# Layer-1 units of 1, 1, 1, 1, 2, 2 tiles in place of 1, 1, 2, 2, 2 in a CIN recommendation tower

**Profiler page.** The page is one execution under the profiler, slowest core; times in us unless marked ns, Lnnn a source line. Parts: engine busy times, 40 slices in busy tenths (PEclk is TensorE's granted clock), DMA queues, the critical chain, the costliest instruction groups (busy, mean ns, idle before and its releaser), DMA issues.

```text
span 105.3 us, 1630 instructions; the slowest of 8 cores (102.2 to 105.3 us)
## 1 busy us (share of the span) xinstructions
PE 98.3 (93%) x459; PEld 75.5 (72%) x459; DVE 66.4 (63%) x213; ACT 59.2 (56%) x196; POOL 72.8 (69%) x71
## 2 busy tenths in 40 slices
PE   5999999999997719999999999999999999999991
PEld 4788796547664217667688887888888888888990
DVE  1004176474999239849898568988748897778111
ACT  3100114437697923279835697894588788886110
POOL 0277405778999998969989668785846889896000
PEclk9999999999999999999999999999999999999999
DMA  0883599911256512383111799400000000000000
GB/s 7 173 213 51 119 227 237 369 45 12 20 22 183 172 23 19 37 219 126 12 22 52 203 217 179 131 8 0 3 6 0 0 3 0 0 0 0 0 6 0
DMA packets 10460, 8.21 MB, mean 78 GB/s; under 512 B 4193, under 2 KB 8986, under 8 KB 10451
## 3 DMA queue, kind: packets, MB, share of 16 engines
q1 hardware_dynamic: 8909, 7.08, 27.9%
q0 software_dynamic: 672, 0.17, 3.3%
q10 hardware_dynamic: 870, 0.86, 3.2%
HBM read 7.91 MB, written 0.20 MB: 77 GB/s over the span
## 4 chain that ended last, share of the span: by engine, by line
PE 61%; DMA 24%; POOL 6%; issue 3%; SPq 2%; ACT 1%; DVE 1%; DVEq 0%
PE x_ps L411 9%; DMA far<-x_scratch 8%; PE ya L442 7%; PE ya L443 7%; PE ya L447 7%; PE yv L442 6%; PE yv L443 6%; PE yv L447 6%; POOL rows L330 6%; DMA rows<-table,ids_sb 6%; DMA w<-w_t 4%; PE x_bank L452 4%; DMA ids_in_sb<-ids_base 3%; DMA x_scratch<-rows 2%; PE yv L494 2%
## 5 line engine op out<-in xcount | busy, mean ns | idle before, releaser
L595 ACT ACTIVATE prod<-ya,x 128x128 f32<-128x128 f32 x160 | 45.9, 376 | 19.0 <-PE ya L447 9.6
L691 DVE SCALAR_TENSOR_TENSOR vacc<-yv,x,vacc 128x128 f32<-128x128 f32 x136 | 38.7, 344 | 9.4 <-PE yv L447 7.0
L351 POOL TENSOR_TENSOR pacc<-pacc,prod 128x512 f32<-128x512 f32 x23 | 29.6, 1288 | 6.5 <-ACT prod L595 4.7
L330 POOL DMA_INDIRECT rows<-table,ids_sb x21 | 24.2, 1153 | 9.5 <-ACT x_held L580 5.0
L411 PE MATMUL x_ps<-far,w1s 120*128 120x256 f32 (+1 forms) x70 | 15.8, 340 | 2.9 <-DVE far L660 2.9
L411 PEld LDWEIGHTS x_ps<-far,w1s 120*128 120x128 f32 x70 | 11.4, 190 | 7.6 <-DVE far L660 4.0
L442 PE MATMUL ya<-w_hi,x_hi 128*128 128x512 f32 x32 | 14.3, 447 | 0.0
L442 PE MATMUL yv<-w_hi,x_hi 128*128 128x512 f32 (+1 forms) x32 | 13.9, 433 | 0.0
L443 PE MATMUL ya<-w_lo,x_hi 128*128 128x512 f32 x32 | 12.6, 392 | 0.0
L447 PE MATMUL ya<-w_hi,x_lo 128*128 128x512 f32 x32 | 12.5, 391 | 0.0
L443 PE MATMUL yv<-w_lo,x_hi 128*128 128x512 f32 (+1 forms) x32 | 12.2, 382 | 0.0
(11 more groups left out here) (76 smaller groups left out, 101.0 us busy)
## 6 DMA issues: line engine op xcount, KB each, us to landing
far<-x_scratch SPq DMA_DIRECT2D x9, 280.0 KB
w<-w_t SPq DMA_DIRECT2D x9, 256.0 KB, 6.1
wt<-w_top SPq DMA_DIRECT2D x2, 512.0 KB
w<-w_both ACTq DMA_DIRECT2D x1, 480.0 KB, 6.2
w<-w_both ACTq DMA_DIRECT2D x1, 360.0 KB, 8.5
near<-x_scratch SPq DMA_DIRECT2D x3, 120.0 KB
rows<-table,ids_sb POOLq DMA_INDIRECT x21, 3.7
w<-w_t SPq DMA_DIRECT2D x1, 192.0 KB, 7.1
```

The lines of the kernel that those rows point to most:

```text
L330: nc.gpsimd.indirect_dma_start(out=rows[u][0:n, j * D:(j + 1) * D], out_offset=None, in_=table, in_offset=bass.IndirectOffsetOnAxis(ap=ids ...
L351: nc.gpsimd.tensor_tensor(out, out, pr[:, j + 1, :], ALU.add).then_inc(added, 1)
L595: last = nc.scalar.activation(prod[:, tile % PROD_BUFS, k, j * S:(j + 1) * S], bank[:, j * S:(j + 1) * S], ACT.Copy, scale=x0_scalar(tile, ...
L691: nc.vector.scalar_tensor_tensor(out=half, in0=bank[:, j * S:(j + 1) * S], scalar=x0_scalar(tile, GM * g + j), in1=half, op0=ALU.mult, op1 ...
```

**Old kernel.**

| what | value |
|---|---|
| time, median of 3 (lowest to highest) | 107.79 us (107.38 to 109.6) |
| the profiled execution's own time | 107.09 us |
| its span, slowest core (all cores) | 105.3 us (102.2 to 105.3) |
| TensorE matmul busy | 98.3 us (93%) |
| VectorE busy | 66.4 us (63%) |
| ScalarE busy | 59.2 us (56%) |
| GpSimd busy | 72.8 us (69%) |

**Computes.**

```python
e = jnp.stack([tbl_f[ids[:, f]] for f in range(39)], axis=1)        # [512, 39, 16]
def _cin_layer(x0, xk, W, b):
    return relu(jnp.einsum('bhd,bmd,shm->bsd', xk, x0, W) + b[None, :, None])
x1 = _cin_layer(e, e, W1, b1)                                       # 128 channels
x2 = _cin_layer(e, x1, W2, b2)                                      # 128 channels
z = concatenate([x1.sum(-1), x2.sum(-1)], axis=-1)
h = relu(concatenate([z, dense_ctx], axis=1) @ W_top1 + b_top1)
y = relu(h @ W_top2 + b_top2) @ W_top3
```

**Change tried.**

`UNIT_TILES` becomes (1, 1, 1, 1, 2, 2): six units, tile 2 and tile 3 each a unit. Unit 2 needs 3 gathers, unit 3 needs 3, units 4 and 5 five each, 22 in all where there were 21. Those of unit 2 stand in GpSimd's pause as before; those of unit 3 stand behind adds of tile 0, of unit 4 behind adds of tile 1, of unit 5 behind adds of tile 2. The tables of positions get an entry for each step to the next unit; the last unit's stay as they were.

```diff
-UNIT_TILES = (1, 1, 2, 2, 2)
+UNIT_TILES = (1, 1, 1, 1, 2, 2)
...
-    T_AT = [3, 3, 1, 1]
-    NEAR_AT = [None, 2, 0, 0]
-    X0_AT = [4, 5, 4, 4]
-    PAIRS_AT = [[4] * KT, [3, 3, 3, 3, 5, 5, 5], [1, 2, 4, 5, 7, 8, 9], [1, 2, 4, 5, 7, 8, 9]]
-    L1_AT = [[5, 5, 5, 6, 6, 6, 6], [5, 5, 6, 6, 7, 7, 8]] + [[6, 7, 8, 10, 11, 12, 13]] * 2
-    RELU_AT = [7, 8, 14, 14]
-    LO_AT = [8, 8, 15, 15]
+    T_AT = [3, 3, 1, 1, 1]
+    NEAR_AT = [None, 2, 0, 0, 0]
+    X0_AT = [4, 5, 4, 4, 4]
+    PAIRS_AT = [[4] * KT, [3, 3, 3, 3, 5, 5, 5], [2, 2, 3, 3, 4, 5, 6], [1, 2, 3, 4, 4, 5, 6], [1, 2, 4, 5, 7, 8, 9]]
+    L1_AT = [[5, 5, 5, 6, 6, 6, 6], [5, 5, 6, 6, 7, 7, 8], [4, 4, 5, 5, 6, 7, 7], [3, 4, 5, 5, 6, 7, 7],
+             [6, 7, 8, 10, 11, 12, 13]]
+    RELU_AT = [7, 8, 8, 8, 14]
+    LO_AT = [8, 8, 8, 8, 15]
...
-    LATE_GATHERS = [(2, 1, 1, 1, 0, 0)] * 2
+    LATE_GATHERS = [(1, 1, 1, 0, 0, 0), (2, 1, 1, 1, 0, 0), (2, 1, 1, 1, 0, 0)]
```

**Forecast.** The prediction took TensorE to bound the kernel from tile 0 on. It added 3.4 us at `sum_tile(2)`, the won 3 us counted, and 1.5 us in tile 4 to 107.8, about 112.7 us, range 109.0 to 116.0.

**Effect.** Slower: a run takes 8.3% more time than it did.

The kernel after takes 117.73 us (median of 6 runs, 116.47 to 120.58), the kernel before 108.14 us (6 runs, 107.38 to 109.76). The ratio is 1.083, with a 95% interval from 1.078 to 1.088: slower. The forecast was slower too, but at 112.7 us with a range up to 116.0.

What follows compares the result with a forecast made beforehand.

Steps and rivals of the forecast that it cites:

- Main cause: Gathered rows for tiles 4 and 5, then 6 and 7, arrive after TensorE wants them; slower by over 2% given 0.75.
- The new wait in tile 3: Tile 3, group 3: rows of use at about 60.8 us, wanted at about 55, so TensorE stands some 6 us.
- The work behind the wait: Tile 3, from group 3 to `sum_tile(2)`: an estimated 4.5 us of work, putting `sum_tile(2)` at about 65.3 us.
- The second wait, in tile 4: Tile 4, group 1: VectorE stands from about 70 us, products at 74, TensorE out of free banks: another 1.5 us or so.
- two terms: `sum_tile(2)` 3.4 us later, the won 3 us counted, plus 1.5 us for the wait in tile 4.
- The 3 us won by tile 2: Layer 1 of unit 2: TensorE's 2.94 us wait for VectorE, and VectorE's for `far`, should go, winning about 3 us.
- The other side named in the prediction: Gather to product about 10 us instead of 15.5: new waits nearly vanish, 105.2 us; faster by over 2% given 0.11.
- the cost of the finer units: On TensorE, two units of 128 columns in place of one of 256 cost an estimated 0.4 us.

**Why the prediction was right in direction and too small.**

**Main cause, called rightly.** The kernel got 8.3% slower because the rows of the last two units (tiles 4 and 5, tiles 6 and 7) reach VectorE and TensorE too late. Before, five gathers behind tile 1's adds served tiles 6 and 7, wanted in tile 4; after, they serve tiles 4 and 5, wanted in tile 3, and those behind tile 2's adds serve tiles 6 and 7, wanted in tile 4. With both units' loads freed from waiting for their gathers and stores the kernel took 108.24 us, a ratio to the kernel before of 0.998 (0.992 to 1.003), against 117.73 us.

**The new wait in tile 3.** The prediction put the start of the last gather for tiles 4 and 5 at 45.3 us and their first product at 60.8, a path of 15.5 us. On the core whose trace it had read they came at 45.46 and 60.41. The step that failed is to let this one core stand for the slowest. Gather to product took 13.5 to 17.3 us over the eight cores after. On the slowest, core 3, the gather started at 46.21 and the product at 63.49, 2.7 us later than forecast. Of its 17.3 us, 3.82 lie between the last store and the issue of the loads, where the core read needed 1.93. When every core waits for its rows such differences pass into its end, and the metric takes the worst: the cores' spans ran from 109.2 to 114.7 us. The core read went from 105.3 to 111.7 us, 6.4 more, where 4.9 were forecast.

**The work behind the wait.** The second term that was too small: the prediction put 4.5 us of work between the first product and `sum_tile(2)`, TensorE's taking up of tile 2's sum, and counted no fall of the clock. With the clock up it takes 4.84 us (core 5 of the kernel after), but on six of eight cores the granted clock fell around the idle stretch, to 0.50 on core 3, the lower of the two levels, and the work took 6.3 to 6.8 us. On core 3 this is 2.3 us over the estimate. So `sum_tile(2)` came at 70.29 instead of 65.3: 3.4 us were forecast against the core before, plus 2.7 for the rows and 2.3 for clock and estimate, is the 8.4 us found. With idle matmuls added where TensorE waits for tiles 4 and 5, the clock stayed up through tile 3 on all cores, yet the time was 117.6 us, as the rows of tiles 6 and 7 were late all the same.

**The second wait, in tile 4.** Forecast as 1.5 us on top; after `sum_tile(2)` the slowest core lost 1.0 us more (its span grew by 9.4 us, `sum_tile(2)` came 8.4 later). But the sum of two terms hid that they are not additive. With only the loads for tiles 4 and 5 freed the kernel took 115.67 us, 1.088 times the kernel before (1.071 to 1.105); with only those for tiles 6 and 7 freed it took 115.38 us, 1.081 times (1.058 to 1.104). With both late the ratio is 1.083. Either alone costs nearly everything.

**The 3 us won by tile 2.** The prediction expected that finer units win 3 us by then. This was the 2.94 us that TensorE waited on one core, the slowest, before the change; on the other seven the same wait was 0 to 1.3 us. Over all cores the median `sum_tile(1)` came only 1.0 us earlier. Instead a wait of 1.23 to 1.28 us for VectorE stood in tile 2 on every core, where its subtraction `w_lo` ran beside a GpSimd add and took 2.2 us. The other side named in the prediction, 105.2 us if rows were fast, is refuted with it: with no wait for rows the time was 108.24 us. There the median core reached `sum_tile(3)` at 69.6 us, 1.4 us later than before the change, where the prediction counted 0.4 us as the cost of the finer units.

**What the fix would cost.** With all eight gathers for tiles 3, 4 and 5 behind tile 0's adds no engine waits for those rows or for the rows of tiles 6 and 7, but the kernel took 112.95 us beside 108.76 for the kernel before: TensorE waited 3.3 us on all cores for GpSimd's first sum, and the granted clock fell behind that wait, to 0.63 for 3 us on the slowest core. Not tried was a kernel that spreads these gathers between the two ends.

**What to carry to other kernels.**

When a change makes units finer, recount for each prefetch the distance between its issue and its first use; here an unchanged slot came to serve a tile that is needed one tile earlier, and a path of 13.5 to 17.3 us was no longer covered. Read waits and path lengths on all cores before you add them up: a wait on the slowest core may be its own, and a path that was hidden counts by its slowest core once it is exposed. Where several prefetches come out of one in-order chain, freeing one gains little, because the next stands behind it.

**What the runs showed of the hardware.**

VectorE's subtraction of two tensors in SBUF and GpSimd's instructions stretch each other. Timelines of VectorE and of GpSimd after, core 3:

```profile
44.81 2.19 DVE L704 TENSOR_TENSOR w_lo<-w,w_hi 128x896 fp32r<-128x896 f32 x1
```

```profile
43.77 0.96 POOL L331 DMA_INDIRECT rows<-table,ids_sb  x1 [0.16 <-POOL pacc L352]
44.75 1.29 POOL L352 TENSOR_TENSOR pacc<-pacc,prod 128x512 f32<-128x512 f32 x1
46.21 1.63 POOL L331 DMA_INDIRECT rows<-table,ids_sb  x1 [0.16 <-issue]
```

Before, on the core read there, the same subtraction took 1.08 us and the gather that started 0.12 us after it 1.80 us in place of 0.95:

```profile
48.66 1.08 DVE L703 TENSOR_TENSOR w_lo<-w,w_hi 128x896 fp32r<-128x896 f32 x1
```

In these overlaps whichever is first keeps its length and the other stretches: behind an add (44.75, before the subtraction's 44.81) VectorE loses 1.1 us, and the gather behind the subtraction costs GpSimd 0.85. It is not so in all of them. On core 3 after, a subtraction of 128x1024 starts 0.15 us ahead of an add, but beside a gather that is still running; it takes 2.51 us, where one that met no add took 1.22, and the add keeps its length:

```profile
38.94 2.51 DVE L704 TENSOR_TENSOR w_lo<-w,w_hi 128x1024 fp32r<-128x1024 f32 x1
```

```profile
38.12 0.94 POOL L331 DMA_INDIRECT rows<-table,ids_sb  x1 [0.27 <-issue]
39.09 1.27 POOL L352 TENSOR_TENSOR pacc<-pacc,prod 128x512 f32<-128x512 f32 x1
```

The Trainium skill, "SBUF — State Buffer", section "Who interferes with whom", says that a VectorE instruction with two SBUF inputs contends with a GpSimd instruction that reads SBUF, and that the order of issue decides which of them waits. The pair at 44.75 and 44.81 agrees, with 2.19 us in place of 1.08; the pair at 38.94 and 39.09 does not by its starts.

The granted clock of TensorE on core 3 was 0.94 from 54.0 to 58.5 us, when it was busy 0.60 of 4.50 us, then 0.50 (the lower level, 1.2 GHz) for 8.5 us, 0.85 from 67 to 71, and 1.00 (2.4 GHz) again from 71 us. Cores 0 and 1, busy 1.90 of those 4.50 us, had 0.62 in the stretch behind it; core 5, busy 1.92 us, stayed at 1.00. So much the same wait cost one core 1.5 us more than another. Two windows of the kernel after, core 3 (busy time of PE, PEld, DVE, ACT and POOL with instruction counts, then granted clock, DMA share and GB/s):

```profile
54.00:58.50 4.50, 0.60 (x3) 0.17 (x1) 1.55 (x6) 0.00 (x0) 4.15 (x5) 0.94 0.38 47
58.50:63.00 4.50, 3.29 (x8) 2.11 (x8) 0.00 (x0) 2.71 (x10) 2.62 (x5) 0.50 0.61 183
```

What made core 3's store take 3.82 us to the issue of the loads, where cores 0 and 5 needed 1.9, stays open. It is not a trait of that core: the same gap for the same unit was 3.2 to 3.6 us on cores 1, 3 and 7 of the kernel with idle matmuls, 3.2 to 3.8 us on cores 1, 2 and 3 of the one with only the loads for tiles 6 and 7 freed, and 1.9 to 2.2 us on the others.
